# A convolution and vector-quantisation kernel: a third output chunk buffer, and the low part of every odd step on VectorE

## The diff under test

A third chunk buffer is laid over `landing[:, 3072:3584]`, the place of `z`, which is free once the second half of the bands is done (a new wait on `s_band` at step 4). Chunk c uses buffer c mod 3, and the semaphores of gathers and stores are counted by threes. `low` becomes a helper of both engines: GpSimd still makes the low parts issued in even steps, VectorE makes those of steps 3, 5, ... 15, each in step j - 2 between `maximum(., 6)` and `maximum(., 7)`. `s_yl` becomes two semaphores, one for each parity.

```diff
@@ -180,6 +180,7 @@
 BANK_OF_TILE = (0, 1, 2, 3, 4, 0, 2, 3)
 BANK_OF_GROUP = (1, 4)
 IDX_SLOTS = 4
+OUTS = 3
 
 
 AT = {("edge", 0): 21, ("edge", 1): 29, ("edge", 2): 38, ("bias2",): 61}
@@ -428,6 +429,7 @@
         kown = sb("kown", [P, KBLOCKS])
 
         outc = sb("outc", [P, 2, CW])
+        outb = [outc[:, 0, :], outc[:, 1, :], landing[:, 3 * JN * ROWS:3 * JN * ROWS + CW]]
         stage = [outc[:, i].rearrange("p (n o) -> p n o", o=P) for i in range(2)]
         top8 = sb("top8", [P, JTILES, 8])
         st1 = sb("st1", [P, XCHUNKS, 6])
@@ -519,15 +521,15 @@
         s_parts = sem("s_parts")
         s_yh = sem("s_yh")
         s_yc = sem("s_yc")
-        s_yl = sem("s_yl")
+        s_yl = [sem(f"s_yl{i}") for i in range(2)]
         s_ysth = sem("s_ysth")
         s_yst = [sem(f"s_yst{i}") for i in range(2)]
         s_tile = sem("s_tile")
         s_yT = sem("s_yT")
         s_yev = sem("s_yev")
-        s_gather = [sem(f"s_gather{i}") for i in range(2)]
+        s_gather = [sem(f"s_gather{i}") for i in range(OUTS)]
         s_glast = sem("s_glast")
-        s_store = [sem(f"s_store{i}") for i in range(2)]
+        s_store = [sem(f"s_store{i}") for i in range(OUTS)]
         s_yedge = sem("s_yedge")
         s_slast = sem("s_slast")
         s_codes = sem("s_codes")
@@ -583,7 +585,17 @@
 
             eng.wait_ge(s_glast, 16 * BLK)
             eng.wait_ge(s_pcopy, JN)
-            eng.dma_start(ov[0, e, :, OUT_LAST], outc[e * ROWS:(e + 1) * ROWS, 1, CW // 2:CW]).then_inc(s_slast, 16)
+            eng.dma_start(ov[0, e, :, OUT_LAST], outb[(XCHUNKS - 1) % OUTS][e * ROWS:(e + 1) * ROWS, CW // 2:CW]).then_inc(s_slast, 16)
+
+        def low(eng, unit, j):
+
+            eng.wait_ge(s_yh, j + 1)
+            if j == 2:
+                eng.wait_ge(s_low0, 1)
+            elif j > 2:
+                eng.wait_ge(s_yst[j % 2], low_stacked(j - 2))
+            unit.tensor_tensor(yl[:, j % 2].rearrange("p w n -> p (w n)"), yc[:, j % 2],
+                               f32(yh[:, j % 2].rearrange("p w n -> p (w n)")), ALU.subtract).then_inc(s_yl[j % 2], 1)
 
         def reorder(src, k, w):
 
@@ -598,7 +610,7 @@
 
         def gathered(c):
 
-            return 16 * CTILES // 2 * (c // 2 + 1)
+            return 16 * CTILES // 2 * (c // OUTS + 1)
 
         def low_stacked(j):
 
@@ -671,9 +683,9 @@
         def _(sp):
             def store_first_half():
 
-                sp.wait_ge(s_gather[1], gathered(XCHUNKS - 1) - 16 * BLK)
+                sp.wait_ge(s_gather[(XCHUNKS - 1) % OUTS], gathered(XCHUNKS - 1) - 16 * BLK)
                 sp.wait_ge(s_pcopy, JN - 1)
-                sp.dma_start(ov[0, :, :, OUT_FIRST], outc[:, 1, 0:CW // 2]).then_inc(s_slast, 16)
+                sp.dma_start(ov[0, :, :, OUT_FIRST], outb[(XCHUNKS - 1) % OUTS][:, 0:CW // 2]).then_inc(s_slast, 16)
 
             def raw_page(p):
 
@@ -691,7 +703,7 @@
                 sp.wait_ge(s_yh, j + 1)
                 for part in (0, 2):
                     stack_part(j, part, yh)
-                sp.wait_ge(s_yl, j + 1)
+                sp.wait_ge(s_yl[j % 2], j // 2 + 1)
                 stack_part(j, 1, yl)
 
             def stack_part(j, part, src):
@@ -758,8 +770,8 @@
                 stack(j)
             store_first_half()
             store_last_half(sp, 0)
-            for i in range(2):
-                sp.wait_ge(s_store[i], 16 * (XCHUNKS // 2 - i))
+            for i in range(OUTS):
+                sp.wait_ge(s_store[i], 16 * len([c for c in range(XCHUNKS - 1) if c % OUTS == i]))
             sp.wait_ge(s_slast, 16 * 3)
 
         @block.tensor
@@ -1059,7 +1071,7 @@
                 act.wait_ge(s_cent, 1)
                 act.wait_ge(s_band, half_of(j) + 1)
                 if j == 2:
-                    act.wait_ge(s_yl, 1)
+                    act.wait_ge(s_yl[0], 1)
                     act.wait_ge(s_ysth, 2)
                 elif j > 2:
                     act.wait_ge(s_yst[j % 2], low_stacked(j - 2))
@@ -1127,7 +1139,7 @@
 
             def columns_out(j, parity):
 
-                dst = outc[:, j // 2 % 2, :].rearrange("p (j g w c) -> p w j g c", j=2, g=4, w=2, c=CH)
+                dst = outb[j // 2 % OUTS].rearrange("p (j g w c) -> p w j g c", j=2, g=4, w=2, c=CH)
                 src = yimage[:, parity * P:(parity + 1) * P].rearrange("p (g c) -> p g c", c=CH)
                 return nc.scalar.copy(dst[:, parity, j % 2], src)
 
@@ -1136,17 +1148,18 @@
                 act.wait_ge(s_yT, j + 1)
                 if j < JN:
                     if j % 2 == 0:
-                        wait(act, s_store[j // 2 % 2], 16 * (j // 4))
+                        wait(act, s_store[j // 2 % OUTS], 16 * (j // 2 // OUTS))
+                    if j == 2 * (OUTS - 1):
+                        act.wait_ge(s_band, 2)
                     columns_out(j, 1).then_inc(s_yev, 1)
                 if j >= 2:
                     columns_out(j - 2, 0).then_inc(s_pcopy, 1)
 
             def store(c):
 
-                act.wait_ge(s_gather[c % 2], gathered(c))
+                act.wait_ge(s_gather[c % OUTS], gathered(c))
                 act.wait_ge(s_pcopy, 2 * c + 2)
-                act.dma_start(ov[0, :, :, c * CW:(c + 1) * CW],
-                              outc[:, c % 2, :]).then_inc(s_store[c % 2], 16)
+                act.dma_start(ov[0, :, :, c * CW:(c + 1) * CW], outb[c % OUTS]).then_inc(s_store[c % OUTS], 16)
 
             def mark_maximum(j, k):
 
@@ -1405,7 +1418,7 @@
                 first_stack(2, yc, s_yc).then_inc(s_ysth, 1)
                 dve.wait_ge(s_rstd[1], 1)
                 nc.vector.tensor_scalar_mul(scale2[:, :], rstd[1][:, :], 2.0).then_inc(s_scale2, 1)
-                first_stack(1, f32(yl[:, :].rearrange("p s w n -> p s (w n)")), s_yl).then_inc(s_low0, 1)
+                first_stack(1, f32(yl[:, :].rearrange("p s w n -> p s (w n)")), s_yl[0]).then_inc(s_low0, 1)
                 dve.wait_ge(s_scale2, 1)
                 lo = slice(2 * CH, 3 * CH)
                 dve.wait_ge(s_high, 1)
@@ -1444,7 +1457,7 @@
             def find_direct(j, k):
 
                 if k == 6 and j % 2 == 0 and j >= IDX_SLOTS:
-                    dve.wait_ge(s_gather[j // 2 % 2], gathered(j // 2 - 2))
+                    dve.wait_ge(s_gather[(j // 2 - 2) % OUTS], gathered(j // 2 - 2))
                 dve.wait_ge(s_top, JTILES * j + k + 1)
                 nc.vector.max_index(direct[:, j % IDX_SLOTS, k - 6, :], top8[:, k, :], work[BANK_OF_TILE[k]])\
                     .then_inc(s_find, 1)
@@ -1553,6 +1566,8 @@
                     one_hot(j - 1)
                 find_group(j, 0)
                 maximum(j, 6)
+                if j % 2 == 1 and j + 2 < JN:
+                    low(dve, nc.vector, j + 2)
                 if j == JN - 1:
                     find_group(j, 1)
                 maximum(j, 7)
@@ -1576,9 +1591,9 @@
             def gather(j, wp, g, at):
                 w = JTILES * (j % 2) + 2 * g + wp
                 nc.gpsimd.indirect_dma_start(
-                    outc[:, j // 2 % 2, w * CH:(w + 1) * CH], None, codebook[:, :],
+                    outb[j // 2 % OUTS][:, w * CH:(w + 1) * CH], None, codebook[:, :],
                     bass.IndirectOffsetOnAxis(at, 0), compute_op=ALU.add)\
-                    .then_inc(s_glast if j == JN - 1 else s_gather[j // 2 % 2], 16)
+                    .then_inc(s_glast if j == JN - 1 else s_gather[j // 2 % OUTS], 16)
 
             def gathers(j):
 
@@ -1595,16 +1610,6 @@
                     gather(j, *COLUMN[TRIPLE * group + 2], third[:, j % IDX_SLOTS, group:group + 1])
                 if j == JN - 1:
                     direct_columns()
-
-            def low(j):
-
-                pool.wait_ge(s_yh, j + 1)
-                if j == 2:
-                    pool.wait_ge(s_low0, 1)
-                elif j > 2:
-                    pool.wait_ge(s_yst[j % 2], low_stacked(j - 2))
-                nc.gpsimd.tensor_tensor(yl[:, j % 2].rearrange("p w n -> p (w n)"), yc[:, j % 2],
-                                        f32(yh[:, j % 2].rearrange("p w n -> p (w n)")), ALU.subtract).then_inc(s_yl, 1)
 
             def weighted_low(m, half):
                 js = PIECES[half]
@@ -1691,15 +1696,15 @@
             quarter(pool, nc.gpsimd, 0, LH)
             other_quarters(pool, nc.gpsimd, 0)
             norm(1)
-            low(0)
-            low(1)
+            low(pool, nc.gpsimd, 0)
+            low(pool, nc.gpsimd, 1)
             spread(pool, nc.gpsimd, 1)
             for slot in (LL, LH):
                 quarter(pool, nc.gpsimd, 1, slot)
             other_quarters(pool, nc.gpsimd, 1)
             for j in range(JN):
-                if j + 2 < JN:
-                    low(j + 2)
+                if j % 2 == 0 and j + 2 < JN:
+                    low(pool, nc.gpsimd, j + 2)
                 gathers(j)
 
     return nc
```

## What the kernel has to compute

```python
LL, HL, LH, HH = dwt_haar(gn(x))
hf = concat(LH, HL, HH)
x1 = lrelu(conv(lrelu(conv(hf, w15)), w25)); x2 = ...; x3 = ...
y = dilated convs of (x1 + x2 + x3)
phf = sigmoid(conv(y, wca)) * hf
x = x + idwt_haar(silu(bn(conv(concat(LL, phf), wcb))), conv(phf, whf), HL, HH)

# the stage of the change, on x of shape (8, 128, 128, 32), codebook (512, 32)
v = gn(x)                                   # one group for each channel
dists = sum(v**2) - 2.0 * v @ codebook.T + sum(codebook**2)
x = x + codebook[argmin(dists)]             # for each pixel
```

## The kernel as it stood

| | before |
|---|---|
| median of 3 runs | 379.69 us (379.46 to 380.19) |
| profiled execution, its time | 381.01 us |
| profiled execution, span of its slowest core | 379.2 us (cores 375.5 to 379.2) |
| PE busy | 305.4 us (81%) |
| VectorE (DVE) busy | 273.0 us (72%) |
| ScalarE (ACT) busy | 151.3 us (40%) |
| GpSimd (POOL) busy | 151.1 us (40%) |
| chain of waits, by engine | PE 41%, DVE 25%, DMA 11%, issue 10%, ACT 6% |

### Profiler output for the unedited kernel

How to read it: one execution, slowest core, us unless ns; L and a number is a source line. 1 busy time by engine, 2 the same in 40 slices (tenths; PEclk the granted TensorE clock), 3 DMA queues, 4 the chain that set the end, 5 groups by cost and what they waited for, 6 DMA issues and landing times.

```text
span 379.2 us, 4451 instructions; the slowest of 8 cores (375.5 to 379.2 us)
## 1 busy us (share of the span) xinstructions
PE 305.4 (81%) x1302; PEld 209.8 (55%) x1310; DVE 273.0 (72%) x612; ACT 151.3 (40%) x281; POOL 151.1 (40%) x177
## 2 busy tenths in 40 slices
PE   6989999999999999997954778577675758585841
PEld 3977777777777877776852334233342324242420
DVE  4876316532474678899297899889797989798780
ACT  2760214300230224331138566365565656563540
POOL 1710000000000000058345987757575776757454
PEclk9999999999999999999885596978696888778685
DMA  6515992441111132144000233424233242323022
GB/s 135 179 43 145 235 234 56 93 120 35 36 48 43 41 78 69 41 96 112 21 2 15 54 59 58 82 53 67 47 57 68 46 69 49 69 47 55 6 34 35
DMA packets 32520, 26.84 MB, mean 71 GB/s; under 512 B 17392, under 2 KB 28784, under 8 KB 32496
## 3 DMA queue, kind: packets, MB, share of 16 engines
q1 hardware_dynamic: 21714, 22.04, 23.2%
q0 software_dynamic: 9216, 1.05, 6.0%
q10 hardware_dynamic: 1566, 3.47, 3.4%
HBM read 11.02 MB, written 2.10 MB: 35 GB/s over the span
## 4 chain that ended last, share of the span: by engine, by line
PE 41%; DVE 25%; DMA 11%; issue 10%; ACT 6%; SPq 2%; POOL 2%; ACTq 1%; POOLq 1%; DVEq 0%
PE ring L946 31%; DMA out<-outc 9%; DVE top L1436 6%; DVE landing L1469 4%; ACT landing L1155 3%; PE ring L866 2%; PE score L946 2%; DVE landing L1357 2%; DVE found L1441 2%; SPq L699 2%; PE ring L847 2%; PE score L847 1%; POOL outc L1578 1%; DVE direct L1449 1%; DVE hfp L1357 1%
## 5 line engine op out<-in xcount | busy, mean ns | idle before, releaser
L1436 DVE MAX8 top<-score 128x8 f32<-128x512 f32 x112 | 72.3, 680 | 2.3 <-PE score L840 2.3
L946 PE MATMUL ring<-hfp,wring 128*128 128x512 f32 x288 | 70.2, 404 | 0.5 <-ACT hfp L1172 0.5
L840 PE MATMUL score<-cst,yst 98*128 98x512 f32 x112 | 59.5, 591 | 8.2 <-DVE cst L1412 4.2
L1578 POOL DMA_INDIRECT outc<-in_codebook,direct x32 | 50.0, 1561 | 37.8 <-DVE direct L1449 32.4
L1155 ACT ACTIVATE landing<-score,top 128x512 bf16<-128x512 f32 x80 | 54.9, 712 | 23.3 <-DVE top L1436 18.0
L946 PEld LDWEIGHTS ring<-hfp,wring 128*128 128x128 f32 x288 | 54.0, 188 | 15.8 <-issue 1.2
L1578 POOL DMA_INDIRECT outc<-in_codebook,third x32 | 49.7, 1553 | 13.3 <-issue 13.3
L1282 DVE CAST wring<-outc 128x384 fp32r<-128x384 f32 (+2 forms) x40 | 14.4, 360 | 46.1 <-DMA outc<-in_weights 24.2
L847 PE MATMUL score<-landing,weighted 128*128 128x512 bf16 x47 | 16.4, 466 | 29.8 <-ACT landing L1155 29.8
L1033 ACT ACTIVATE landing<-ring,prm 128x512 f32<-128x512 f32 x18 | 12.3, 688 | 70.2 <-PE ring L946 69.4
L840 PEld LDWEIGHTS score<-cst,yst 98*128 98x128 f32 x112 | 25.3, 237 | 24.9 <-issue 10.2
(11 more groups left out here) (177 smaller groups left out, 494.1 us busy)
## 6 DMA issues: line engine op xcount, KB each, us to landing
outc<-in_weights SPq DMA_DIRECT2D x34, 192.0 KB, 2.6
yst<-yh SPq DMA_DIRECT2D x120, 32.0 KB
hfp<-hfp SPq DMA_DIRECT2D x12, 255.0 KB, 5.8
landing<-in_x SPq DMA_DIRECT2D x8, 256.0 KB, 7.5
yst<-yl SPq DMA_DIRECT2D x60, 32.0 KB
out<-outc ACTq DMA_DIRECT2D x7, 256.0 KB
sidep<-hfp SPq DMA_DIRECT2D x12, 127.5 KB, 2.7
sidep<-hfp ACTq DMA_DIRECT2D x12, 127.5 KB, 2.4
```

Of the source, the lines that this page charges most:

```text
L840: nc.tensor.matmul(work[BANK_OF_TILE[k]], yst[0:KST, j % YSLOTS, g, wp], cst[0:KST, :], start=True, stop=True).then_inc(s_tile, 1)
L946: t = nc.tensor.matmul(sums[GBANK[key]][:, 0:width, :], wring[rows, p % NR, PLACE[tap, int(term == WLOW)], :], src[rows], start=(i == firs ...
L1436: nc.vector.max(top8[:, k, :], work[BANK_OF_TILE[k]]).then_inc(s_top, 1)
L1578: nc.gpsimd.indirect_dma_start(outc[:, j // 2 % 2, w * CH:(w + 1) * CH], None, codebook[:, :], bass.IndirectOffsetOnAxis(at, 0), compute_o ...
```

## On the chip

Run time went down by 3.9%.

| | before | after |
|---|---|---|
| median | 379.9 us (379.46 to 380.19) | 364.9 us (364.73 to 365.36) |
| ratio after / before | | 0.9608, 95% interval 0.9591 to 0.9625 |
| span of the profiled execution | 379.2 us | 362.9 us (its time 364.78 us) |

The kernel is 15.0 us faster. The lines that answer to the earlier trace rows, windows of single steps of the slowest core: steps 5, 6, 11 and 12, so the first and third row are odd steps, the second and fourth even ones. Columns as before: length, busy us of PE, PEld, DVE, ACT and POOL, granted clock, DMA share, GB/s.

What follows compares the result with a forecast made beforehand. VectorE was taken to set odd steps, and ScalarE's copy waiting for a store to lengthen even ones. Terms -18.3 + 2.8 + 1 = -14.5 us gave 365.2 us, range 362.0 to 370.0.

Steps and rivals of the forecast that it cites:

- The copy's wait goes, and the even step falls to that of a step without a store: Last stage, even steps from step 4: copy's store wait goes, steps fall from 12.1 to 9.04 us, -18.3 us.
- VectorE sets the rest, so its added work is paid in full: Odd steps, where VectorE has no slack: seven added 128x256 subtractions of 0.40 us, +2.8 us, all on the path.
- One microsecond put aside for GpSimd's subtraction on the one-hot rows, or for a lower clock: Even steps: +1 us in case GpSimd's remaining subtraction slows VectorE's one-hot rows, or PE's clock bites.
- The other side, 382.5 us, if gathers or transfers stood behind the store: Even steps held by GpSimd's serial gathers or stacking transfers stay near 12.1 us; 379.7 + 2.8 = 382.5 us; slower: 0.03.

## Review

### Why the prediction was right in its total, and by how much its terms were off

**The main cause.** The 15.0 us come from the third chunk buffer. In the kernel before, ScalarE's first copy of each even step from step 4 on waited for the store issued some 8.7 us earlier to leave the buffer, 15.5 us in six waits, and TensorE and VectorE stood behind what ScalarE does after that copy. On VectorE this shows as idle time in front of its four one-hot rows (the instructions that turn the indices into operands of TensorE's lookup), here on the slowest core before (line, instructions, busy us and mean ns, idle us and its releaser):

```profile
L1469 DVE TENSOR_SCALAR landing<-landing,kown 128x512 bf16<-128x512 f16 x64 | 24.1, 437 | 13.3 <-ACT landing L1162 11.5 <-issue 1.8
```

and after the change:

```profile
L1482 DVE TENSOR_SCALAR landing<-landing,kown 128x512 bf16<-128x512 f16 x64 | 20.5, 379 | 0.0
```

With the third buffer alone the kernel took 363.2 us (ratio 0.9555, against 0.9608 of the full change). Cutting each store to a quarter, with two buffers and nothing else changed, gave 363.24 us and the same even step, 8.93 us against 8.89. So it is the store's time in the reused buffer and no other limit.

**The copy's wait goes, and the even step falls to that of a step without a store: right.** The measure taken for it was step 2, 9.04 us, as it reuses no buffer. Even steps took 8.94 us after the change, against 11.91 before. The forecast term was -18.3 us, the measured one -17.3: it took 12.1 us, the length of one such step on the slowest core, for all six, where the mean over cores and steps is 11.83, and 9.04 for what is left, where it is 8.95. The forecast put the gap between store and reuse at some 18 us; it is 24.8 us in the trace, because the reuse comes three steps after the store and no longer in the next one. The error cost nothing, as either is well over 8.7. The Trainium skill, page "Perfetto Trace Analysis", section "Optimization Strategy", takes the same gap coming back regularly on the engine that should be saturated as a possible sign of too few buffers; the trace agrees: six gaps in front of VectorE's one-hot rows, 13.3 us together, gone with one more buffer.

**VectorE sets the rest, so its added work is paid in full: right in kind, a little high in size.** The forecast was 7 x 0.40 = 2.8 us, estimated from an operation said to have 384 columns and to take 0.54 us. That 0.54 is the mean of a group of mixed shapes; apart, its instructions of 384 columns took 562 ns and those of 256 columns 425 ns. The subtraction does take the forecast 0.40 us, but the odd steps grew by 2.2 us in sum, 0.31 each, so that it costs less than it lasts: in the trace the next instruction on VectorE starts 0.32 us after it.

```profile
273.94 0.40 DVE L597 TENSOR_TENSOR yl<-xord,yh 128x256 fp32r<-128x256 f32 x1
...
274.26 0.68 DVE L1449 MAX8 top<-score 128x8 f32<-128x512 f32 x1
```

The full change against the third buffer alone is 0.9608 against 0.9555, 2.0 us. This half of the change is a loss: GpSimd could have kept all of its low parts, as it was busy 7 us of a 9 us step with all of them.

**One microsecond put aside for GpSimd's subtraction on the one-hot rows, or for a lower clock: not needed, and the collision had the other sign.** It was counted as a cost of the kernel after; it was a cost of the kernel before, which the change took away. The even step came out at 8.94 us, below the 9.04 of the estimate. Without the store wait GpSimd's subtraction starts 2.2 us after the start of the one-hot rows, when they are over; they take 1.31 us, against 2.08 before. Part of what the buffer gave is thus the end of that collision: 0.8 us of the 3.0 in each even step; the other 2.2 is, by its size, VectorE's idle time from above (13.3 us in six steps). Nor did the granted clock show in the steps that were compared: two odd ones of the same 9.26 us had 0.68 and 0.82.

**The other side, 382.5 us, if gathers or transfers stood behind the store: did not come about.** With the stores cut short and nothing else changed the even steps fell to 8.93 us, and with the third buffer and full stores to 8.89, so neither held them.

**The total.** The gain of the buffer was put 1.0 us too high, the cost of the added subtractions 0.6 us and the reserve for the collision and the clock 1.0 us too high; they cancel to about half a microsecond, and the total (365.2 forecast, 364.9 measured) is nearer than its parts. That is luck.

**What was not foreseen.** With two buffers, the subtractions on VectorE should largely have hidden in the store wait, as they run after the store's issue. With them alone the kernel took 382.68 us, 1.0075 times before, which is what their 2.8 us in full would give, but by another way. Some 0.3 us of each did hide, but the one-hot rows in the next step went from 2.08 to 2.36 us, with GpSimd's subtraction now inside them; with that subtraction taken off GpSimd too, they fell to 1.25 us and the kernel to 0.9997 of before, in spite of seven subtractions more on VectorE. What lengthened the remainder of those even steps by 0.08 us was not looked into.

### What to carry to other kernels

Where a step is long by a wait for a store in a reused buffer, take its length without the wait from an early step that has nothing to wait for, not from the engines' busy times (here 9.04 us, against 8.95 measured; VectorE's busy time in a long step, 10.19 us, would have misled); a store cut short shows at once whether anything stands behind the wait. Judge the two halves of such a change apart: here the buffer gave 17 us, and relieving an engine that had 2 us to spare in every step, at the cost of the one that sets the step, gave 2 back. And a sum that comes out right can hold a term with the wrong mechanism, as the microsecond for the collision here: look whether the steps that should have changed did.

### What the runs showed of the hardware

Four one-hot rows on VectorE (128x512, f16 to bf16, from and to SBUF) took 1.14 us alone and 2.55 us with GpSimd's 128x256 f32 subtraction (1.33 us) inside, 1.4 us more, about the whole length of GpSimd's instruction. A single row takes the most of it, as the shortest, the median and the longest of them show (in ns), on the core with that subtraction inside:

```profile
L1482 DVE TENSOR_SCALAR landing<-landing,kown x64: 332/344/1335, 215.7 to 366.8; 128x512 bf16<-128x512 f16 x64
```

and on a core without any in reach, in the kernel with all low parts on VectorE:

```profile
L1482 DVE TENSOR_SCALAR landing<-landing,kown x64: 328/342/651, 217.5 to 366.5; 128x512 bf16<-128x512 f16 x64
```

Over the 8 cores the rows took 1.25 us without it in reach, 2.08 where it started on average 0.02 us behind their start, and 2.36 where that was 0.34 us. The Trainium skill, page "SBUF — State Buffer", section "Who interferes with whom", says that VectorE in a 2-port mode and GpSimd contend for a shared pair of ports, that one instruction holds it to its end and that the other waits in full. The trace agrees in that one row lasts 1.33 us, as long as GpSimd's instruction, where it would take 0.34. The four rows together lose that whole length only where the subtraction starts well inside them, as in the step above (1.4 us); the means are 1.1 us at 0.34 us and 0.8 us at 0.02 us. Which mode they ran in no row tells.
